# Place numbers and edge factors in a PSUM bank in four edge passes of a graph network

## The edit

Ahead of each pass the place numbers are copied into the first 128 columns of a PSUM bank (bank 2 in pass a, bank 7 in b and f); the comparison reads them there. The edge factors are written to eight columns of the same bank and read there by the scaling. In b and f the code bits then have bank 6 alone.

```diff
+        iop = lambda bank: PS[:, bank, 0:128].unsqueeze(1).broadcast_to([128, 4, 128])
+        ewp = lambda bank, q: PS[:, bank, 128 + 4 * q:132 + 4 * q]
 def k_ve(ve, g, r):                                   # pass f
-    ve.tensor_tensor(TBo[r % 4].rearrange("p (k n) -> p k n", n=128), io4, low(0, g),
+    ve.tensor_tensor(TBo[r % 4].rearrange("p (k n) -> p k n", n=128), iop(7), low(0, g),
                      ALU.is_equal).then_inc(s_kh, 1)
 def a_ve(ve, p, l):
-    ve.tensor_tensor(aOH[:, rf, :, :], io4, low(0, gf), ALU.is_equal).then_inc(S.oh, 1)
+    ve.tensor_tensor(aOH[:, rf, :, :], iop(2), low(0, gf), ALU.is_equal).then_inc(S.oh, 1)
-    ve.tensor_tensor(aEW[:, qw, :], aEX[:, rw, 0:4], we, ALU.mult).then_inc(S.p3, 1)
+    ve.tensor_tensor(ewp(2, qw), aEX[:, rw, 0:4], we, ALU.mult).then_inc(S.p3, 1)
     ve.tensor_tensor(aR[:, qw, :, 0:128], aG[:, rw, :, 0:128],
-                     aEW[:, qw, :].unsqueeze(2).broadcast_to([128, 4, 128]), ALU.mult).then_inc(S.r, 1)
+                     ewp(2, qw).unsqueeze(2).broadcast_to([128, 4, 128]), ALU.mult).then_inc(S.r, 1)
...
+    own(ve, "ve", ve.tensor_copy(PS[:, 2, 0:128], iof[:, :]))
 def onehot_ve(ve, at, o, g, r, OH):                   # pass b
-    ve.tensor_tensor(OH[:, r, :, :], io4, low(o, g), ALU.is_equal).then_inc(S.oh, 1)
+    ve.tensor_tensor(OH[:, r, :, :], iop(7), low(o, g), ALU.is_equal).then_inc(S.oh, 1)
 def b_ve(ve, p):                                      # and the same in f_ve
-    ve.tensor_tensor(bEW[:, q, :], bEX[:, r % 4, :], w2, ALU.mult).then_inc(S.p3, 1)
+    ve.tensor_tensor(ewp(7, q), bEX[:, r % 4, :], w2, ALU.mult).then_inc(S.p3, 1)
     ve.tensor_tensor(bR[:, q, :, 0:128], bG[:, r % 4, :, 0:128],
-                     bEW[:, q, :].unsqueeze(2).broadcast_to([128, 4, 128]), ALU.mult).then_inc(S.r, 1)
+                     ewp(7, q).unsqueeze(2).broadcast_to([128, 4, 128]), ALU.mult).then_inc(S.r, 1)
+    own(ve, "ve", ve.tensor_copy(PS[:, 7, 0:128], iof[:, :]))
 def b_ac(ac, p):                                      # and the same in f_ac
-    bits_ac(ac, 1, *f, bTBb, 6, 2)
+    bits_ac(ac, 1, *f, bTBb, 6, 1)
 def b_pe(pe, p):                                      # and the same in f_pe
-    bits_pe(pe, 1, *f, bTBt, 6, 2)
+    bits_pe(pe, 1, *f, bTBt, 6, 1)
```

More of the change, by code:

```diff
@@ L714, in build @@
         aTM, aE, aLR, aOLD, aT2 = room(fa, 2), room(fa, 4), room(fa, 4), room(fa, 2, 2), room(fa, 2, 2)
-        aY, aDD, aEX, aEW, aNB = room(fa, 2, 2, 3), room(fa, 8, 6), room(fa, 8, 6), room(fa, 2, 4), room(fa, 1)
+        aY, aDD, aEX, aNB = room(fa, 2, 2, 3), room(fa, 8, 6), room(fa, 8, 6), room(fa, 1)
         aSF = B2[:, 0:NB * 2]
@@ L892, in build @@
         bG, bOH, bR = room(fb, 4, 4, TW), room(fb, 8, 4, 128), room(fb, 2, 4, 133)
-        bE, bLR, bDD, bVA, bEW, bSV = (room(fb, 2, 4) for _ in range(6))
+        bE, bLR, bDD, bVA, bSV = (room(fb, 2, 4) for _ in range(5))
         bEX = room(fb, 4, 4)
@@ L1093, in body @@
                     g, r = f
-                    bits_ac(ac, 0, g, r, TBb, 6, 2)
+                    bits_ac(ac, 0, g, r, TBb, 6, 1)
                     ac.wait_ge(s_kn, kat(0) + g + 1)
@@ L1104, in body @@
                 if f := turn(j, u, 2):
-                    bits_pe(pe, 0, *f, TBt, 6, 2)
+                    bits_pe(pe, 0, *f, TBt, 6, 1)
                 if f := turn(j, u, 1):
```

## The program it belongs to

```python
for l in range(2):
    xt, et = x @ W[l], he_attr @ W[l]
    a = leaky_relu(xt[row] @ att[:H] + et[col] @ att[H:])
    ex = exp(a - segment_max(a, col)[col])
    alpha = ex / segment_sum(ex, col)[col]
    eout = segment_sum((Binv[col] * stoich * alpha)[:, None] * xt[row], col)    # by hyperedge
    nout = segment_sum((Dinv[row] * stoich * alpha)[:, None] * eout[col], row)  # by node
    x = tanh(layernorm(nout + bias) + x)
```

## Where the time went without the edit

| what | value |
|---|---|
| median of 3 runs | 14,769.4 us (14,703.58 to 14,805.28) |
| the profiled execution's own time | 14,747.62 us |
| its span | 14,745.9 us |
| busy in the span | PE 8,530.4, DVE 8,092.3, POOL 7,872.8, ACT 5,152.2 us |
| passes a, b, a, f, roughly | 1,140 to 2,690, 2,700 to 4,200, 4,230 to 5,790 and 5,810 to 7,350 us |

### One profiled run, no edit

How to read it: one execution, slowest core, us unless ns; L and a number is a source line. 1 busy time by engine, 2 the same in 40 slices (tenths; PEclk the granted TensorE clock), 3 DMA queues, 4 the chain that set the end, 5 groups by cost and what they waited for, 6 DMA issues and landing times. The chain is left out here.

```text
span 14745.9 us, 181796 instructions
## 1 busy us (share of the span) xinstructions
PE 8530.4 (58%) x47949; PEld 6722.7 (46%) x47949; DVE 8092.3 (55%) x30580; ACT 5152.2 (35%) x14757; POOL 7872.8 (53%) x7789
## 2 busy tenths in 40 slices
PE   7886666444446665444344456777755555455554
PEld 5675666333346665333233445565533333333333
DVE  7665666544456665444522225666656555556556
ACT  3453443222234333222211114555534344344443
POOL 2335665566645555666556654666534444344443
PEclk7666666666666666665566668989875555555555
DMA  1111111344421112666433333444333333333332
GB/s 15 7 29 45 42 43 42 84 111 112 112 60 42 42 42 70 173 172 172 127 101 110 112 98 108 123 119 119 116 90 89 87 89 90 87 87 91 89 90 81
DMA packets 712734, 1297.07 MB, mean 88 GB/s; under 512 B 196563, under 2 KB 369073, under 8 KB 711217
## 3 DMA queue, kind: packets, MB, share of 16 engines
q0 software_dynamic: 282368, 575.57, 18.1%
q1 hardware_dynamic: 388992, 615.05, 13.1%
q10 hardware_dynamic: 40368, 94.82, 1.7%
HBM read 1050.01 MB, written 234.74 MB: 87 GB/s over the span
## 5 line engine op out<-in xcount | busy, mean ns | idle before, releaser
L614 POOL DMA_INDIRECT WK<-tab,IDX x4640 | 4579.9, 987 | 2995.0 <-issue 1310.4
L1444 POOL DMA_INDIRECT B<-tab,IDX x1856 | 1770.4, 954 | 2032.9 <-ACT B L1574 1237.6
L1463 DVE TENSOR_REDUCE WK<-PS 128x4 f32<-128x1024 f32 x928 | 1131.2, 1220 | 1153.2 <-remote 1013.3
L1589 PE MATMUL PS<-B 27*128 27x512 bf16 x1856 | 771.9, 530 | 1318.3 <-DVE WK L1463 832.8
L882 PE MATMUL PS<-WK,B 128*128 128x2 f32 x3712 | 735.7, 320 | 1001.0 <-DVE WK L795 841.2
L882 PEld LDWEIGHTS PS<-WK,B 128*128 128x128 f32 x3712 | 730.5, 292 | 1112.6 <-issue 1111.2
L1574 ACT ACTIVATE B<-B 128x33 f32<-128x33 f32 x5568 | 1211.0, 308 | 8.0
L1622 PE MATMUL PS<-B,H 128*128 128x132 f32 x3712 | 884.8, 432 | 387.9 <-DVE ACC L1476 353.4
L614 POOL DMA_INDIRECT H<-tab,IDX x928 | 916.8, 988 | 348.4 <-issue 266.8
L1622 PEld LDWEIGHTS PS<-B,H 128*128 128x128 f32 x3712 | 824.6, 331 | 588.2 <-issue 581.9
L907 DVE TENSOR_TENSOR ACC<-ACC,PS 128x129 f32 x928 | 266.6, 287 | 1275.8 <-remote 930.4
(11 more groups left out here) (422 smaller groups left out, 19838.7 us busy)
## 6 DMA issues: line engine op xcount, KB each, us to landing
H<-onehots SPq DMA_DIRECT2D x232, 768.0 KB
B<-onehots SPq DMA_DIRECT2D x232, 384.0 KB
onehots<-B ACTq DMA_DIRECT2D x232, 384.0 KB
WK<-tab,IDX POOLq DMA_INDIRECT x4640
onehots<-WK SPq DMA_DIRECT2D x232, 256.0 KB
B<-onehots SPq DMA_DIRECT2D x232, 256.0 KB
WK<-onehots SPq DMA_DIRECT2D x232, 256.0 KB
onehots<-B SPq DMA_DIRECT2D x232, 128.0 KB
```

The source lines that it names most:

```text
L614: po.indirect_dma_start(out=G[:, g % n, k, :], out_offset=None, in_=table, in_offset=bass.IndirectOffsetOnAxis(ap=IDX[:, idx, t:t + 1], ax ...
L1444: po.indirect_dma_start(out=eG[:, g % 4, k, :], out_offset=None, in_=tab[TW3], in_offset=bass.IndirectOffsetOnAxis(ap=IDX[:, o, t:t + 1], ...
L1463: ve.tensor_reduce(eM2[:, g, b:b + 2, 2 * i:2 * i + 2, 1] if isinstance(g, int) else eM2[:, bass.ds(g, 1), b:b + 2, 2 * i:2 * i + 2, 1].re ...
L1589: mm = pe.matmul(PS[:, b + h, :], eSEL[:, b + h, :], eET[:, r, 512 * i:512 * i + 512], start=True, stop=True)
```

## Forecast, written ahead of the run

VectorE was not taken as the limit; the rest of the loop set much of the pace. Of 189 us of gather stretches, about 39 plus about 14, some 55 us, come off, giving 14,715 us, range 14,575 to 14,800.

## Measured

The kernel now needs 2.5% more time.

The changed kernel takes 15,152.7 us (median of 10 runs, 15,097.2 to 15,186.0) against 14,784.9 us of the kernel before on the same chips: 1.0248 times as long, 95% interval 1.0225 to 1.0271. It is slower by about 368 us.

The account below looks back on a forecast made before the run.

Parts of the forecast that it names:

- VectorE's wide operations keep their length: Two 512-wide operations per group: 689 ns reading PSUM and SBUF, 0.68 us with both inputs in SBUF; VectorE itself gains nothing.
- The stretch of the gathers: GpSimd's gathers in the four passes: they stand still until VectorE lets go of SBUF, 189 us in all.
- A third to a fifth of that comes off the path: Saving counted: a third of the second and fourth passes' 117 us, a fifth of the other two's 72, some 55 us.
- The rest of the loop sets much of the pace: In the four passes, register loads, ScalarE and one-hot stores and loads set much of the pace; little stretch lies on the path.
- the single bank for the code bits: Two passes: the matmul's wait for the 0.76 us eviction, if in all 464 groups' loop, costs 353 us, giving 15,122 us.

## Review

### Why the prediction was wrong

The prediction was 14,715 us, between 14,575 and 14,800; the kernel takes 15,152.7 us against 14,784.9 before.

- **VectorE's wide operations keep their length: right.** The scaling takes 679 ns and the comparison 683 in the passes a, 682 and 686 before.
- **The stretch of the gathers is GpSimd standing still while VectorE reads two inputs from SBUF, and the change removes it: right.** 189 us were forecast for the four passes (36, 76, 36 and 41); the gathers' sum fell by 181.9 us (36, 76, 22 and 48), and their longest from 1,538 to 1,067 ns. The Trainium skill, page "SBUF — State Buffer", section "SBUF: two separate sides", says that a VectorE operation with two SBUF inputs takes a port pair that it shares with GpSimd, for its whole length, against a GpSimd operation that reads SBUF. The trace agrees: a gather that began 0.03 us after such a scaling took 1.50 us, one that began 0.08 us after a scaling with its factors in PSUM took 0.95.
- **A third to a fifth of that comes off the path, some 55 us: wrong, in sign.** This is the step that failed. It took the stretches for a loss that at worst is hidden. They acted as breaks in the rows of gathers, and let TensorE's finished results out: in the first pass a of the kernel before, late results came out in the middle of 62 of the 63 rows of eight gathers with a stretch of over 1.25 us, after the change in 15 of 112 rows. Without the stretches most late results wait for the end of a row of eight gathers: the waits of VectorE in the first pass a whose end the profile does not name, TensorE's late results, rose from 386 us in 138 cases to 607 us in 154 (in the largest group from 2.8 to 5.2 us each), and the four passes grew by 154, 62, 141 and 26 us.
- **The rest of the loop sets much of the pace, named as register loads, ScalarE and one-hot transfers: wrong in what it left out.** TensorE's late results are not among them. In the passes a VectorE's longest waits were for a semaphore of TensorE: in one of them the matmul had ended by 2,013.6 us by its record, its semaphore rose at 2,019.61, 0.02 us after the row's last gather had landed, and VectorE started at 2,019.63.
- **The strongest way to the other side, the single bank for the code bits, 353 us and 15,122 us: near the measured time by chance.** With the bits in one bank and nothing else the kernel takes 1.0019 times as long (1.0002 to 1.0037), some 30 us.

The main cause, as the runs show it: the change took the breaks out of the gathers, and TensorE's results are held back while gathers run without a break. With a break of about 1.4 us after every four gathers in the two passes a, and all else as changed, no result but one was held back over 1 us in them, they took 1,500 and 1,493 us where the change had made 1,677 and 1,667 us of 1,523 and 1,526, and the whole kernel took 14,763.6 us, the time of the kernel before run beside it (14,762.7 us; 0.9996, 0.9977 to 1.0016). The kernel before with the very same breaks had passes a of 1,575 and 1,566 us: with everything let out, the change does gain the 75 us per pass that its shorter gathers promise. So reading PSUM is not what costs in these two passes, which make 295 of the 383 us that the four lost.

In b and f the cause is shown less directly: breaks of 0.7 us in the changed kernel brought them from 1,479 and 1,469 us to 1,413 and 1,427, against 1,417 and 1,443 before. The kernel before with the same breaks had 1,410 and 1,385: equal in b, but 42 us shorter in f, where the changed kernel's VectorE still waited 425 us for TensorE's sums at no end that the profile names, against 112 us. Breaks that let everything out were not tried in b and f. Open stays how much loss goes with how many breaks: reading PSUM in the comparison alone and in the scaling alone each cost 1.1%, though the first takes 123 us off the gathers' sum and the second 101. Open as well is what in a gather holds TensorE's results back, its descriptors, its transfers or its semaphores, and why a stretch often lets them out only 4.7 us later; that was not tried.

### What to carry to other kernels

A stall that only one engine shows may be what lets another one go on: before taking it away, look at what happens on all engines during and just after it. Where a wait ends at nothing that the profile names, look up which instruction raises the semaphore, and when it ended by its record; if the end of the wait lies microseconds behind, price the wait by what runs meanwhile. Where indirect gathers run in rows beside dependent matmuls, try a pause between the groups: two small memsets per group made the kernel before 1.35% faster (0.9865, 0.9840 to 0.9890).

### What the runs showed of the hardware

While GpSimd's gathers start every 1.25 us in rows, TensorE's results are over 1 us late in more than half of the recorded cases in the four passes (shares of 0.57 to 0.65 before, 0.52 to 0.64 after), a tenth of all by 5.3 us or more in the passes a; VectorE's and ScalarE's updates of their semaphores came within 0.02 us of their ends in nearly all cases. Between 250 and 1,000 us of the program, where indirect transfers start over 3 us apart and not in rows, none of TensorE's was late. A pause of 1.4 to 1.6 us after every four gathers brings the share to 0.00 in the passes a, one of 0.7 us does not (0.61 and 0.63 in the changed ones). The Trainium skill, page "SBUF — State Buffer", section "SBUF: two separate sides", says that of the engines' ports only the pair shared by VectorE and GpSimd causes contention and that TensorE waits on nobody. Whether a port has any part in the late results no run here shows; VectorE, at any rate, once stood idle for 5.00 us behind matmuls of TensorE that had ended by their records.
